# Two-block attention and expert kernel: order of the first loads, shared up product in rounded passes, place of VectorE's low halves in the last stage

### What does this kernel compute?

```python
# 1: L0 cross attention of c = layernorm(x) against the context q (64 rows a batch)
s = (c @ w_c + b_c)[:, :, None] + (q @ w_q + b_q)[:, None, :] + einsum('bcd,bqd,d->bcq', c, q, w_cq) + b_cq
a = softmax(s, axis=2);  c2q = einsum('bcq,bqd->bcd', a, q)
b_att = softmax(max(s, axis=2), axis=1);  q2c = einsum('bc,bcd->bd', b_att, c)[:, None, :]
x = x + concatenate([c, c2q, c * c2q, c * q2c], -1) @ W_l.T + b_l
# 2: L0 feed-forward: 2 of 8 experts by a gate, and a shared expert for every row
logits = xn @ gate_w + gate_b;  top_w, top_i = top_k(logits, 2)
x = x + sum over the two of softmax(top_w) * (gelu(xn @ w1[e] + b1[e]) @ w2[e] + b2[e])
x = x + gelu(xn @ ws1 + bs1) @ ws2 + bs2
# 3: L1 attention of layernorm(x) against the context, 16 heads of 64, with a mask
weights = softmax(einsum('btnd,bfnd->bnft', k, q / 8) + mask);  x = x + (weights @ v) @ wo
# 4: L1 feed-forward
x = x + relu(layernorm(x) @ w1 + b1) @ w2 + b2
```

### What was edited?

There are four parts.

1. **The first turn.** The loads get four semaphores: `w_loaded` (w_cq, w_q, w_c), `offsets_loaded` (the three biases), `wl_loaded` (wl_rows and b_l) and `gate_loaded`. load(1) goes ahead of b_l, gate_w and gate_b. Each engine waits where it uses a load: VectorE runs `statistics1(0)` and `norm_shift1(0)` before `bias_sum`, and waits for the gate's loads ahead of turn 0. The transposes of wl_rows and ScalarE's copy wl_t move into turn 0, behind the scores and behind q_t. GpSimd sets the routing constants first and waits for wl_rows and b_l only. ScalarE begins with one exponential of a constant (the same at the start of phase_c).
2. **The shared up product** becomes `split_matmul`, three passes for each of the four parts. The halves of ws1 are made at the end of turn 0 (high on ScalarE, low on VectorE); of xn, ScalarE makes the high half in `take_xn`, beside the copy that the gate needs, and VectorE the low half in the new `low_xn(c)`, between `norm_shift1` and `add_shared(d, 0)`. The bank of the transposed xn is free after `low_xn`.
3. **down(d, 1)** on TensorE moves ahead of `sum_counts` (and `sum_totals`); in turn 17 VectorE's `add_shared(d, 1)` moves ahead of `place_tiles`.
4. **phase_c.** GpSimd's `add_experts(2)` moves ahead of `root4(1)`. `shift` is split in two, and for slot 0 `low_first("xnb", 1)` stands between the halves. `low_part("xn", 1)` moves from behind `normalise_probs(2)` to behind `shift(2)`. `low_ctx(g + 1)` moves from the end of slot k = 3 of the group before to slot k = 0 of group g, behind `normalise_x4(p - 2)` and ahead of `normalise_probs(p)`.

```diff
+        offsets_loaded, wl_loaded, gate_loaded = m.sem("offsets_loaded"), m.sem("wl_loaded"), m.sem("gate_loaded")
...
         scattered, ctx_stored = [m.sem(f"scattered{i}") for i in range(KEPT)], m.sem("ctx_stored")
-        W_LOADS = 11
...
         def filled():
-            yield ("wl", 0)
...
                     yield ("s", a)
+                if t == 0:
+                    yield ("wl", 0)
+                if d is not None:
+                    yield ("down", d, 1)
...
                     yield ("totals", 0)
-                if d is not None:
-                    yield ("down", d, 1)
...
                     "up": (h_ready, SC * g + part + 1), "c2q": (c2q_ready, g + 1), "q2c": (cq_ready, g + 1),
-                    "xt": (xt_ready, g + 1), "totals": (totals_read, 1)}[kind]
+                    "xt": (xn_low, g + 1), "totals": (totals_read, 1)}[kind]
...
             for n, name in enumerate(("L0_xattn_b_cq", "L0_xattn_b_c", "L0_xattn_b_q")):
-                sp.dma_start(biases[:, n:n + 1], T[name].partition_broadcast(P)).then_inc(w_loaded, 16)
-            sp.dma_start(b_l[:], T["L0_xattn_b_l"].partition_broadcast(P)).then_inc(w_loaded, 16)
-            sp.dma_start(wl_rows[:], T["L0_xattn_W_l"]).then_inc(w_loaded, 16)
-            sp.dma_start(gate_w[:], T["L0_ffn_gate_w"]).then_inc(w_loaded, 16)
-            sp.dma_start(gate_b[:], T["L0_ffn_gate_b"].partition_broadcast(P)).then_inc(w_loaded, 16)
+                sp.dma_start(biases[:, n:n + 1], T[name].partition_broadcast(P)).then_inc(offsets_loaded, 16)
+            sp.dma_start(wl_rows[:], T["L0_xattn_W_l"]).then_inc(wl_loaded, 16)
             load(1)
+            sp.dma_start(b_l[:], T["L0_xattn_b_l"].partition_broadcast(P)).then_inc(wl_loaded, 16)
+            sp.dma_start(gate_w[:], T["L0_ffn_gate_w"]).then_inc(gate_loaded, 16)
+            sp.dma_start(gate_b[:], T["L0_ffn_gate_b"].partition_broadcast(P)).then_inc(gate_loaded, 16)
...
+            set_route_constants()
             root1(0)
-            set_route_constants()
-            pool.wait_ge(w_loaded, 16 * (W_LOADS - 1))
-            pool.wait_ge(shared_loaded, 64)
             root1(1)
+            pool.wait_ge(wl_loaded, 32)
...
-            act.wait_ge(w_loaded, 16 * (W_LOADS - 1))
-            act.wait_ge(full, full_at("wl", 0))
-            act.copy(wl_t[:].rearrange("p a b -> p (a b)"), bank("wl", 0)[:]).then_inc(wl_copied, 1)
+                act.copy(xn_s.high[:], bank("xt", g)[:]).then_inc(xn_high, 1)
...
+            act.wait_ge(zeros_set, 1)
+            act.activation(warm[:], minus_half[:, 0:1], ACT.Exp)
             normalise1(0)
+            act.wait_ge(w_loaded, 48)
...
                     take_c_and_q(a)
+                if t == 0:
+                    act.wait_ge(full, full_at("wl", 0))
+                    act.copy(wl_t[:].rearrange("p a b -> p (a b)"), bank("wl", 0)[:]).then_inc(wl_copied, 1)
+                if a is not None:
...
                     take_hidden(c, range(SC // 2, SC))
+                if t == 0:
+                    act.wait_ge(shared_loaded, 64)
+                    act.copy(ws1_s.high[:], ws1[:]).then_inc(ws1_high, 1)
...
+            def low_xn(g):
+                dve.wait_ge(xn_high, g + 1)
+                dve.tensor_tensor(xn_s.low[:], bank("xt", g)[:], xn_s.high[:], ALU.subtract).then_inc(xn_low, 1)
...
-            dve.wait_ge(w_loaded, 16 * (W_LOADS - 1))
-            dve.wait_ge(zeros_set, 3)
-            step(dve.tensor_reduce(bias_sum[:], biases[:], AX.X, ALU.add))
...
             norm_shift1(0)
+            dve.wait_ge(zeros_set, 3)
+            dve.wait_ge(offsets_loaded, 48)
+            step(dve.tensor_reduce(bias_sum[:], biases[:], AX.X, ALU.add))
             statistics1(1)
+            dve.wait_ge(gate_loaded, 32)
...
                     norm_shift1(t + 1)
+                if c is not None:
+                    low_xn(c)
...
                 if c == G - 1:
+                    add_shared(d, 1)
...
                     batch_weights(a)
-                if d is not None:
+                if d is not None and c != G - 1:
...
                     statistics1(t + 2)
+                if t == 0:
+                    dve.wait_ge(ws1_high, 1)
+                    dve.tensor_tensor(ws1_s.low[:], ws1[:], ws1_s.high[:], ALU.subtract).then_inc(ws1_low, 1)
...
                     if g == 0 and j == 0:
-                        pe.wait_ge(shared_loaded, 64)
-                    pe.matmul(w[:], ws1[:, j * P:(j + 1) * P], xn_t[:], start=True, stop=True).then_inc(full, 1)
+                        pe.wait_ge(ws1_low, 1)
+                    if j == 0:
+                        pe.wait_ge(xn_low, g + 1)
+                    split_matmul(pe, w[:], ws1_s, xn_s, lambda a: a[:, j * P:(j + 1) * P], lambda x: x[:]).then_inc(full, 1)
...
             pe.wait_ge(masks_set, 2)
-            pe.wait_ge(w_loaded, 16 * (W_LOADS - 1))
-            w = begin("wl", 0)
-            for j in range(4):
-                last = pe.transpose(w[:, j * P:(j + 1) * P], wl_rows[:, j * D:(j + 1) * D], ident[:])
-            last.then_inc(full, 1)
...
                 if c is not None:
+                    if c == 0:
+                        pe.wait_ge(gate_loaded, 32)
...
                 if a is not None:
+                    if a == 0:
+                        pe.wait_ge(w_loaded, 48)
                     make_scores(a)
+                if t == 0:
+                    pe.wait_ge(wl_loaded, 32)
+                    w = begin("wl", 0)
+                    for j in range(4):
+                        last = pe.transpose(w[:, j * P:(j + 1) * P], wl_rows[:, j * D:(j + 1) * D], ident[:])
+                    last.then_inc(full, 1)
+                if d is not None:
+                    feed_down(d, 1)
...
                     sum_totals()
-                if d is not None:
-                    feed_down(d, 1)
...
             gather(2, (3,))
+            add_experts(2)
             root4(1)
-            add_experts(2)
...
+            act.activation(warm[:], ident[:, 0:1], ACT.Exp)
...
-            def shift(p):
+            def mask_scores(p):
...
+            def subtract_maxima(p):
+                flat = shifted[:].rearrange("p h (j t) -> p (h j) t", t=S)
...
+            def shift(p):
+                mask_scores(p)
+                subtract_maxima(p)
...
-            shift(0)
+            mask_scores(0)
             low_first("xnb", 1)
+            subtract_maxima(0)
...
             shift(2)
+            low_part("xn", 1)
...
             normalise_probs(2)
-            low_part("xn", 1)
...
             add_attention(2)
-            low_ctx(2)
...
                 normalise_x4(p - 2)
+                if k == 0 and g + 1 < G:
+                    low_ctx(g + 1)
...
                     low_part("xn", g + 2)
-                    low_ctx(g + 2)
```

6 lines of the change are left out of this document (5 added, 1 removed).

### Where does the old version spend its time?

The page is one execution under the profiler, slowest core; times in us unless marked ns, Lnnn a source line. Parts: engine busy times, 40 slices in busy tenths (PEclk is TensorE's granted clock), DMA queues, the critical chain, the costliest instruction groups (busy, mean ns, idle before and its releaser), DMA issues.

```text
span 1372.4 us, 41789 instructions
## 1 busy us (share of the span) xinstructions
PE 1290.7 (94%) x16144; PEld 1136.1 (83%) x16145; DVE 986.1 (72%) x2428; ACT 780.1 (57%) x1482; POOL 517.5 (38%) x557
## 2 busy tenths in 40 slices
PE   4899999996999999988999999999999999999976
PEld 3788888875999999976788888888888888888866
DVE  3688888866655555537788788878877887788673
ACT  3455556642655555546656665666666666666632
POOL 2266666654122222247344324432443344332000
PEclk9899999998899999999999999999999999999988
DMA  3123242211422222221110111011101110110000
GB/s 104 45 74 128 76 137 78 76 68 64 137 76 77 76 77 77 65 77 39 29 33 13 31 35 33 14 31 35 33 14 29 37 31 15 29 37 14 8 4 16
DMA packets 86510, 71.06 MB, mean 52 GB/s; under 512 B 25072, under 2 KB 73200, under 8 KB 86352
## 3 DMA queue, kind: packets, MB, share of 16 engines
q1 hardware_dynamic: 74752, 42.71, 10.9%
q0 software_dynamic: 11600, 26.10, 6.0%
HBM read 40.73 MB, written 28.05 MB: 50 GB/s over the span
## 4 chain that ended last, share of the span: by engine, by line
PE 39%; DVE 10%; issue 3%; ACT 2%; POOL 1%; DMA 0%; DVEq 0%; POOLq 0%; ACTq 0%
PE c_ps_w L83 17%; PE c_ps_w L1566 7%; PE c_ps_w L1583 4%; PE c_ps_s L1532 4%; PE c_ps_w L1555 3%; PE c_ps_w L1541 3%; DVE c_r_max L1944 2%; DVE c_shifted L1942 2%; DVE c_shifted L1945 2%; PE c_ps_w L1463 1%; DVE c_probs L1957 1%; DVE c_xn_t_low L1867 1%; DVE k_ctx_t_low L898 1%; ACT c_o_t L1747 1%; ACT c_q_t L1719 1%
## 5 line engine op out<-in xcount | busy, mean ns | idle before, releaser
L1376 POOL TENSOR_TENSOR c_rstd<-c_var,c_minus_half 128x1 f32<-128x1 f32 x64 | 35.7, 558 | 353.7 <-DVE c_var L1925 353.6
L92 POOL DMA_INDIRECT sorted_x<-a_xn,f_slot_of x128 | 128.4, 1003 | 92.4 <-PE a_ps_w L767 36.0
L1566 PEld LDWEIGHTS c_ps_w<-c_wo,c_o_t 128*128 128x128 f32 x1024 | 125.1, 196 | 33.9 <-ACT c_o_t L1747 27.1
L1566 PE MATMUL c_ps_w<-c_wo,c_o_t 128*128 128x128 f32 x1024 | 130.9, 282 | 20.7 <-ACT c_o_t L1747 20.6
L1350 POOL DMA_INDIRECT c_back<-sorted_y,k_y_row_of x112 | 110.9, 991 | 102.2 <-PE c_ps_w L1555 52.9
L1109 PE MATMUL d_ps_y<-e_w_all,d_h_t 128*128 x1136 | 138.7, 276 | 0.0
L1109 PEld LDWEIGHTS d_ps_y<-e_w_all,d_h_t 128*128 128x128 f32 x1136 | 133.6, 193 | 0.0
L980 POOL DMA_DIRECT2D sorted_y<-d_y_rows x71 | 50.8, 716 | 208.6 <-DVE d_y_rows L1011 204.3
L1942 DVE TENSOR_TENSOR c_shifted<-c_ps_s,c_mask 128x1024 f32<-128x1024 f32 x64 | 78.3, 1224 | 57.8 <-PE c_ps_s L1532 57.7
L1719 ACT ACTIVATE c_q_t<-c_ps_w 128x512 f32<-128x512 f32 x120 | 70.2, 602 | 85.7 <-PE c_ps_w L83 84.7
L1058 ACT ACTIVATE d_h_t<-d_ps_h,d_biases 128x256 f32<-128x256 f32 x284 | 112.0, 476 | 2.5 <-PE d_ps_h L83 2.0
(11 more groups left out here) (250 smaller groups left out, 3554.7 us busy)
## 6 DMA issues: line engine op xcount, KB each, us to landing
d_x_rows<-sorted_x SPq DMA_DIRECT2D x71, 128.0 KB, 2.1
sorted_y<-d_y_rows POOLq DMA_DIRECT2D x71, 128.0 KB, 2.2
k_X<-in_x SPq DMA_DIRECT2D x16, 256.0 KB, 3.0
a_q_rows<-in_ctx SPq DMA_DIRECT2D x16, 256.0 KB, 3.3
ctx_cols<-a_q_t SPq DMA_DIRECT2D x16, 256.0 KB, 2.0
k_ctx_raw<-ctx_cols SPq DMA_DIRECT2D x16, 256.0 KB, 2.8
out<-k_X SPq DMA_DIRECT2D x16, 256.0 KB, 3.1
sorted_x<-a_xn,f_slot_of POOLq DMA_INDIRECT x128, 2.2
```

The costliest lines, as they stand in the source:

```text
L92: pool.indirect_dma_start(out=sorted_x, out_offset=bass.IndirectOffsetOnAxis(ap=slot_of[:, choice, t:t + 1], axis=0), in_=xn2[:, k, :], in ...
L1566: last = pe.matmul(w[:, 0:D], o_t[:, j, :], wo[:, j, :], start=(j == 0), stop=(j == J - 1))
```

### How long did it take before?

| | |
|---|---|
| median of 3 runs | 1377.8 us (1377.33 to 1378.2) |
| the profiled execution's own time | 1374.36 us |
| its span in the trace | 1372.4 us |
| mean granted clock of TensorE (1 is 2.4 GHz) | 0.976 |
| busy: PE, PEld | 1290.7 us (94%), 1136.1 us (83%) |
| busy: DVE, ACT, POOL | 986.1 us (72%), 780.1 us (57%), 517.5 us (38%) |

### Faster or slower?

The kernel now needs 1.4% less time.

The changed kernel takes 1359.77 us, the median of 4 runs (1358.46 to 1360.24), against 1377.9 us for the kernel before (1377.33 to 1378.2): a ratio of 0.986, 95% interval 0.9846 to 0.9875. So 18.1 us went, where 26 were forecast.

A forecast was written before the change was run, and what follows sets the result against it. TensorE was taken to set the first stage's turn, VectorE close behind, and to run nearly unbroken in the second attention. Terms -6.6 - 3.2 + 0 - 4.2 - 11.9 = -25.9 gave 1352 us, range 1343 to 1364.

The forecast's parts named there:

- Term 1: First turn of the first stage: first score maximum at 13.8 us instead of 20.51, -6.6 us (-5.0 to -6.9).
- Rival (c): First turn only exchanges waits: load(1) or gate_b late, first maximum at 17, gain 3.3 instead of 6.6; 1355 us; chance 0.08.
- Term 2: Shared up product in the first stage's turns: turn from 17.78 to 17.6 us, -3.2 us in all (-6.7 to +2).
- if all its waits on TensorE vanish: Steady first-stage turn: VectorE loses waits of 0.60 and 0.25 us, gains low_xn's 0.60 to 0.69, giving 17.53 to 17.62.
- no pause: First stage, before the maxima's transposition: low_xn frees its bank about 0.7 us after s_max, while other TensorE work stands ahead.
- Rival (d): Slower by the clock: VectorE-set turns give TensorE short pauses that lower its clock; 1383 to 1440 us; chance 0.06.
- Rival (a): First stage: TensorE keeps the bound in all turns, low_xn fitting VectorE's 0.85 us of pauses; -6.7, 1348.5 us; chance 0.13.
- Term 3: End of the first stage: turn 16 gains 1.5 us or more, turn 17 loses 1.5 to 3.1; 0 (-1.6 to +1.6).
- Term 4: First slots of the second attention: removing TensorE's and VectorE's waits lets shift(3) come earlier, -4.2 us (-3 to -5.4).
- what is late next: First slots, second attention: after the removed waits, add_experts(1) and then add_experts(2) on GpSimd limit the statistics; the latter ends at 651.2.
- Term 5: Second attention, moved low_ctx: TensorE's 0.77 us pause goes, 0.85 us for each of 14 groups, -11.9 us (-6 to -13).
- Rival (b): Second attention: low context only moves its delay, probabilities reach TensorE late in the next slot; no gain there, 1364 us; chance 0.12.

The follow-up runs named there:

- e9: Changed kernel with one GpSimd wait exchanged: ahead of group d's second scatter it waits for the scores of a, not down(d, 0); 1351.92 us, 0.9808.
- e2: Changed kernel with statistics1(t + 2) on VectorE moved between the second statistics and normalise2(b), into the wait for GpSimd's root; 1353.16 us, 0.9795.
- e4: Changed kernel with GpSimd's four scatters of group d moved behind down(d, 1), and two of c following the root together; 1391.35 us, 1.0072.
- e3: As e2, with low_xn(c) also moved ahead of logits(c) on VectorE; 1352.47 us, 0.9795 of the kernel before.
- e5: As e3, with part 3 undone: the counts' sum again ahead of down(d, 1) on TensorE; 1349.69 us, 0.9787 of the kernel before.
- e6: Changed kernel with part 3 alone undone: the counts' sum again ahead of down(d, 1); 1357.12 us, 0.9838 of the kernel before.
- e7: Changed kernel with the first-slot edits of the second attention undone (add_experts(2), low_first, low_part at old places), low_ctx still moved; 1359.3 us, 0.9856.
- e8: Changed kernel with all undone but part 1 (the first turn) and the move of low_ctx; 1357.16 us, 0.9847 of the kernel before.
- e11: As e8, with the GpSimd wait exchanged as in e9; 1358.02 us, 0.984 of the kernel before.
- e1: Changed kernel with part 2 alone undone: shared up product back to one float32 matmul a part, without low_xn or rounding copies; 1365.93 us, 0.9882.
- e12: As e5, with the GpSimd wait exchanged as in e9; 1354.32 us, 0.98 of the kernel before.
- e10: As e5, with e9's exchanged wait and the scatters of c moved behind GpSimd's wait for z and its offset_x; 1358.74 us, 0.9849.

### Why was the prediction right or wrong?

**Term 1 was right** for the reason given: 13.67 against the 13.8 forecast, and neither new wait took it back. Rival (c), 17 us there, is out.

**Term 2 failed in the step "if all its waits on TensorE vanish".** The step added up VectorE's work and took its waits for TensorE as something that only shrinks when TensorE gets faster. One did (the gate, 0.60 to none), the other doubled (the scores, 0.25 to 0.51). Start to start, turn 9 of VectorE changes by +0.60 for low_xn, as forecast, -0.70 for the gate's pause, +0.26 between the scan and the maximum, +0.22 for a_chosen and -0.05 for the rest, which is +0.33: the turn of 18.11. The forecast of 17.6 lacks just the second pair, 0.48. In e9 a_chosen keeps its 0.22 and only the wait for the scores is gone, and the turn is 17.62, so in this kernel it is the late signal that decides. Both stand beside GpSimd's scatters, a queue that the prediction named for the end of the stage and nowhere in the turn. The prediction's "no pause" before the transposed maxima failed too: TensorE waits there for low_xn, which follows the late maximum, 0.34 us in the turn above. The price of the up products was on the safe side: a pair takes 1.48 us, where 1.58 was taken as the most:

```profile
182.42 0.49 PE L83 MATMUL a_ps_w<-a_xn_s_high,a_ws_s_high 128*128 128x512 f32 x1
...
183.90 1.05 PE L806 MATMUL a_ps_w<-a_a_t,a_q_rows 128*128 128x128 f32 x8
```

What the runs showed in its place: e9, which exchanges one wait of GpSimd and nothing else, brings the turn to 17.62 and the kernel to the forecast's gain. e2 comes to 17.66 by filling VectorE's pause, with the scatters shifted as well. The prediction's own account of the slack was the clue it did not use: it called VectorE the new bound and the 1.27 us for the root a pause that stays, and did not ask what lay free to fill it.

For a_chosen the rows agree in part with a rule of the Trainium skill (SBUF — State Buffer, section "SBUF: two separate sides"): VectorE's operations in a mode of two ports share a pair of ports with GpSimd as an exclusive lock, and whoever comes second waits for the whole of the other's instruction. By it, if a_chosen runs in such a mode, it would end with the scatter, and at 192.83 it does. e4 has 0.20 us with no scatter beside it. But the whole of the scatter it can't be. In the kernel before, a_chosen starts 0.19 us into a scatter and is done in 0.20:

```profile
178.55 0.96 POOL L92 DMA_INDIRECT sorted_x<-a_xn,f_slot_of  x1 [0.30 <-PE a_ps_w L839]
178.74 0.20 DVE L525 TENSOR_SCALAR a_chosen<-f_rank_all 128x32 f32<-128x32 f32 x1
```

So it is in e2, e3 and e5, 0.26 to 0.29 us into a scatter; in the changed kernel it starts 0.64 us into one. The measurement decides: in these runs only the later part of a scatter held the operation up. The late signals of TensorE the rule does not explain.

**Rival (d), slower by the clock, is refuted**: with pauses of 0.34 to 0.40 and 0.16 to 0.18 us in the steady turns, and one of 1.1 in turns 6 and 12, the granted clock is 1.00 from turn 3 to turn 15 (66.44 to 284.50). The rule that spoke for it (the Trainium skill, TensorE: Matmul & The Clock Gate, "A second HAM failure mode: psum-queue depth-cycling") is not borne out in these turns. Longer pauses did go with a lower clock: in e4, where TensorE stands still for 1.16 to 1.67 us once in each of 12 turns, the clock is at its lower level for 3.4 us in five of them. **Rival (a)**, TensorE's bound in all turns, is out with the turns above 17.78.

**Term 3 was right as a sum, for another split.** In turn 17 the counts' sum waits behind the down products, as the bound said:

```profile
315.50 5.60 PE L864 MATMUL a_ps_w<-a_ws,a_h_t 128*128 128x128 f32 x32
320.94 0.29 PE L842 MATMUL a_ps_w<-f_cum,f_ones 128*128 128x8 f32 x2
```

The last gate starts 3.91 us earlier than before (317.71 to 313.80), the last slots only 1.54 (324.53 to 322.99): 2.4 us lost there. e6 finds 0.03 us between the orders for the whole of that stretch. With the turn filled they differ: 58.46 us from the maximum of turn 15 to the experts in e3, 54.38 in e5 with the old order.

**Term 4 failed in the step "what is late next".** The waits named did go, but the mask of slot 5 stands where it stood, with the edits and without them (e7, e8, e11), and that of slot 3, which was to come 4 us earlier, stands 53.79 us behind the stage's first matmul, against 54.19 before. The next late thing was read from VectorE and GpSimd alone: the shift of slot 3 was let come 4.89 us earlier once TensorE's waits were gone. (Half of 4.2 us ahead of 653.1 is 651.0, not the 651.2 there; it changes nothing.) TensorE did not deliver: it paused by itself among the scores, 3.3 us in nine pauses over 598:700, and 1.27 us before an output product, and it ran at a lower clock in two stretches, where before it had one:

```profile
620.00:626.00 6.00, 4.68 (x84) 3.93 (x83) 4.31 (x7) 3.00 (x5) 3.84 (x4) 1.00 0.17 44
626.00:629.00 3.00, 3.00 (x12) 2.48 (x11) 2.93 (x3) 1.30 (x3) 2.47 (x3) 0.57 0.00 0
664.00:667.00 3.00, 3.00 (x9) 2.32 (x9) 2.80 (x3) 0.69 (x2) 0.08 (x1) 0.50 0.05 14
```

In these windows of the changed kernel the clock's column reads 1.00, 0.57 and 0.50, the last of them the lower level of 1.2 GHz throughout; the first fall comes right behind the scores with their pauses. The kernel before had one such stretch of 3.4 us in these slots, at 647. That the pauses brought the clock down is not shown, and two runs speak against the pauses alone: e8 and e11 have four such pauses of 0.37 to 0.45 us in a row in these slots and no lower clock there. Nor did the edits alone bring the pauses: e7, e8 and e11, without them, have 2.7 to 2.8 us of such pauses over the same slots, the kernel before 0.1. So why TensorE did not deliver stays open.

**Term 5 was right**: by the masks of the groups' first slots 0.83 to 0.90 us in each of 12 later groups and 1.25 in one, where 0.85 was taken, and 2.4 more in the last four slots and the end, which were not forecast. Rival (b) is out: no pause came back before the transposed probabilities.

**Sum.** Three terms held, and two steps failed: in term 2 a gain was booked on one engine without asking who signals to it and when, in term 4 without asking what the engine that comes free would do next. The direction and the range held, and the size was 18 instead of 26. 1359.77 lies only 1.2 us inside the forecast's own upper bound of 1361, with turns of 18.1 us, which the prediction itself names as a sign of being wrong: that it lies inside that bound is luck, since the stretch of term 5 gave 2 us more than was taken, in the last four slots and the end, for which the prediction had no reason. In the traces 12.1 us are missing: 8.1 in term 2, 5.0 in term 4 and 1.2 in the two stretches that were to stay, less 0.2 and 2.0 that terms 1 and 5 gave more. e9, with one wait exchanged, gives 9.9 of them back (span 1348.7 against 1358.6), 8.3 of these in term 2's stretch.

**Still open.** Why the signals come late is not settled: the changed kernel, e1, e6, e7 and e8, which share part 1, have it in the steady turn, and the kernel before does not, though it has the same two scatters beside its scores (177.14 and 178.55, scores at 178.92, maximum at 179.75). e11 and e12 show that a wait cures one signal and can leave the next one late. Whether the scatters' issue itself or their transfers hold the signals was not tried apart; in e10 the last three updates come 1.8 us behind the end of the last scatter on GpSimd.
